# First pass of a fused state-space and feed-forward kernel: another order of wide and narrow weight blocks

### Which function is being tuned?

```python
# u: (4, 4096, 2048)
x = u + ln(ssm(ln(u)))                 # 32 complex states, scan along the 4096 tokens, + D*u
W = (wq - 128.0) * scale[:, None]      # gate, up: (5632, 2048); down: (2048, 5632)
h = silu(ln(x) @ Wg.T) * (ln(x) @ Wu.T)
out = x + ln(h @ Wd.T)
```

### What does the change do?

Pass 0 gets 24 narrow slots at its start instead of 22. From slot 24 on, the 20 wide blocks and the 24 repeated narrow ones take turns instead of following each other. FRONT, BUS and BACK of the second and third group, and the first down weights, get new slots. The second group's apply moves behind the SiLU of the slot after the norm, its transposes come two slots after the statistics instead of three, and its sums use other PSUM banks, which takes a wait away. The places of the weight buffers come from a search for the least recently read free buffer. The 1 MB load of the down scales (`sdrep`) is issued after the second group's `x1` stores, no longer ahead of the lead's.

```diff
-ENTER = 22
+ENTER = 24
-FRONT = (None, (0, 1, 2, 3), (20, 21, 23, 24, 26, 27, 30, 31),
+FRONT = (None, (0, 2, 4, 5), (20, 22, 24, 25, 28, 29, 34, 35),
-BUS = (None, (4, 7), (24, 28, 30, 35), ...
-BACK = (None, (11, 13), (32, 35, 39, 42), ...
+BUS = (None, (4, 8), (26, 31, 34, 40), ...
+BACK = (None, (12, 15), (36, 40, 44, 48), ...
+A_SOON = (False, True, False, False, False)
+A_TR = (None, 2, 3, 3, 3)
-WD0_ISSUE = ((43, 48, 51, 54), ...
-WD0_CONV = ((48, 53, 57, 61), ...
+WD0_ISSUE = ((49, 53, 57, 59), ...
+WD0_CONV = ((54, 58, 62, 64), ...
 def slot(p, i):
     if i < ENTER:
         return i, 0, 256
-    if i < HB:
-        return i, 0, NTOK
-    return i - HB, 256, NTOK
+    m = i - ENTER
+    twos = (m * ENTER) // HB
+    if ((m + 1) * ENTER) // HB > twos:
+        return twos, 256, NTOK
+    return ENTER + m - twos, 0, NTOK
 def places():
+    until = ({2: slot_of(24), 3: slot_of(32)},
+             {2: slot_of(28), 3: slot_of(36), 4: slot_of(40)})
+    ...
+            free = [x for x in range(7) if n < until[k].get(x, NS[0])
+                    and (x < 5 or n >= LATE)]
+            x = min(free, key=lambda x: (read.get(x, -1), x))
+LATE = 47
 def sum_bank(q, c):
-        return ps[c] if q == 0 else ps[s5_base(q) + c % 2]
+        if q == 0:
+            return ps[c]
+        return ps[7 - c % 2] if q == 1 else ps[s5_base(q) + c % 2]
 # SyncE
             u_tile(1, j)
-        q_.dma_start(sdrep[:, :], d_in["sd"]).then_inc(sd_in, 16)
         for k in range(LEAD):
             x1_store(0, k)
...
             x1_store(1, k)
+
+        q_.dma_start(sdrep[:, :], d_in["sd"]).then_inc(sd_in, 16)
 # ScalarE, step(q, s, late)
+            if late == A_SOON[q]:
+                for j in range(2 * no):
+                    if s == fr[j] + (1 if late else 2):
+                        apply_a(q, j)
 # TensorE, insert(q, s, half)
-                    if s == fr[j] + 3:
-                        if j == 2:
-                            t.wait_ge(sum_ev, sums_through(blk0(q)))
+                    if s == fr[j] + A_TR[q]:
                         transposes(q, tj["a", fi0(q) + j], ...
```

More of the change, by code:

```diff
@@ L36 @@
 LEAD = GN[0]
-ENTER = 22
+ENTER = 24
 NS = (HB + ENTER, HB, HB, HB)
 S0 = tuple(sum(NS[:i]) for i in range(NP))
-FRONT = (None, (0, 1, 2, 3), (20, 21, 23, 24, 26, 27, 30, 31),
+FRONT = (None, (0, 2, 4, 5), (20, 22, 24, 25, 28, 29, 34, 35),
          (6, 7, 10, 11, 13, 14, 17, 18), (6, 7, 10, 11, 13, 14, 17, 18))
-BUS = (None, (4, 7), (24, 28, 30, 35), (10, 16, 17, 23), (10, 16, 17, 23))
-BACK = (None, (11, 13), (32, 35, 39, 42), (20, 23, 27, 30),
+BUS = (None, (4, 8), (26, 31, 34, 40), (10, 16, 17, 23), (10, 16, 17, 23))
+BACK = (None, (12, 15), (36, 40, 44, 48), (20, 23, 27, 30),
         (20, 23, 27, 30))
+A_SOON = (False, True, False, False, False)
+A_TR = (None, 2, 3, 3, 3)
 QD = 2
 XQD = 3
-WD0_ISSUE = ((43, 48, 51, 54), (31, 35, 38, 41), (31, 35, 38, 41), ())
-WD0_CONV = ((48, 53, 57, 61), (35, 39, 42, 44), (35, 39, 42, 44), ())
+WD0_ISSUE = ((49, 53, 57, 59), (31, 35, 38, 41), (31, 35, 38, 41), ())
+WD0_CONV = ((54, 58, 62, 64), (35, 39, 42, 44), (35, 39, 42, 44), ())
 X1_AT = (14, 18, 22, 26)
@@ L69, in slot, with slot_of @@
         return i, 0, 256
-    if i < HB:
-        return i, 0, NTOK
-    return i - HB, 256, NTOK
+    m = i - ENTER
[3 more added lines that the diff above has]
+    return ENTER + m - twos, 0, NTOK
 def hb_done(p, hb):
-    return S0[p] + hb + 1 + (HB if p == 0 and hb < ENTER else 0)
+    return S0[p] + 1 + max(i for i in range(NS[p]) if slot(p, i)[0] == hb)
+def slot_of(hb):
+    return next(i for i in range(ENTER, NS[0]) if slot(0, i)[0] == hb
+                and slot(0, i)[1] == 0)
 def places():
[L82 to L100, removed]
+    until = ({2: slot_of(24), 3: slot_of(32)},
+             {2: slot_of(28), 3: slot_of(36), 4: slot_of(40)})
+    at = []
+    for k in range(2):
+        read, mine = {}, []
+        for n in range(NS[0]):
+            free = [x for x in range(7) if n < until[k].get(x, NS[0])
+                    and (x < 5 or n >= LATE)]
+            x = min(free, key=lambda x: (read.get(x, -1), x))
+            read[x] = n
+            mine.append(x)
+        at.append(mine)
+    gate, up = at
+    for n in range(NS[0], S0[-1] + NS[-1]):
+        gate.append((1, 4, 0)[(n - NS[0]) % 3])
+        i = (n - NS[0]) % HB
+        up.append((0, 1, 4)[i % 3] if i < HB - 4 else (i + 1) % 2)
     return gate, up
+LATE = 47
 SPLIT = 4
@@ L407, in build_program @@
         for j in (2, 3):
-            if s == FRONT[1][j] + 3:
+            if s == FRONT[1][j] + A_TR[1]:
                 tj["a", fi0(1) + j] = len(tj)
@@ L1080, in step @@
             no, fr, bk = GN[q], FRONT[q], BACK[q]
+            if late == A_SOON[q]:
+                for j in range(2 * no):
+                    if s == fr[j] + (1 if late else 2):
+                        apply_a(q, j)
             if not late:
-                for j in range(2 * no):
-                    if s == fr[j] + 2:
-                        apply_a(q, j)
                 for k in range(no):
@@ L1087, in step @@
                         apply_x(GO[q] + k)
-            else:
+            if late:
                 for j in ((2, 3) if q < QD else ()):
-                    if s == fr[j] + 3:
+                    if s == fr[j] + A_TR[q]:
                         evac_a(q, j)
```

### Where does the old version spend its time?

One profiled execution on the slowest core, in us unless ns is written; L12 is line 12 of the kernel. 1 busy time (PEld: TensorE's weight loads), 2 busy tenths in 40 slices (PEclk: granted clock), 3 DMA queues, 4 the chain that ended last, 5 costly groups with the idle time before them and its releaser, 6 DMA issues.

```text
span 1950.5 us, 26014 instructions; the slowest of 8 cores (1945.6 to 1950.5 us)
## 1 busy us (share of the span) xinstructions
PE 1886.0 (97%) x9690; PEld 949.2 (49%) x9854; DVE 687.4 (35%) x1066; ACT 295.8 (15%) x347; POOL 401.6 (21%) x662
## 2 busy tenths in 40 slices
PE   2899999999999999999999999999999999999998
PEld 2784447754444444444444444444444444444444
DVE  7464455213224446312224445521322211110224
ACT  5423213100013211100002221110001100000002
POOL 6442224300012313210002232311001111110002
PEclk8899999999999999999999999999999999999999
DMA  9997749934268656854419764784432755542333
GB/s 269 319 319 238 197 172 314 409 127 159 102 224 305 205 155 212 289 210 159 161 59 351 227 205 156 253 285 166 159 126 91 271 176 197 173 151 84 149 149 117
DMA packets 122219, 394.46 MB, mean 202 GB/s; under 512 B 51056, under 2 KB 51056, under 8 KB 104560
## 3 DMA queue, kind: packets, MB, share of 16 engines
q0 software_dynamic: 66528, 297.30, 44.3%
q1 hardware_dynamic: 55568, 95.48, 15.4%
HBM read 204.79 MB, written 33.55 MB: 122 GB/s over the span
## 4 chain that ended last, share of the span: by engine, by line
PE 94%; DMA 3%; DVE 2%; issue 1%; DVEq 0%; ACT 0%; POOL 0%; POOLq 0%; ACTq 0%; SPq 0%
PE ps L1447 30%; PE ps L1433 30%; PE ps L1478 29%; DMA arena<-wu 1%; PE ps L1496 1%; PE ps L1265 1%; DMA x1sp<-arena 1%; DMA arena<-u 1%; PE ps L1243 1%; PE ps L1300 1%; DVE arena L1594 1%; PE ps L1508 0%; PE ps L1185 0%; PE ps L1280 0%; DVE arena L1645 0%
## 5 line engine op out<-in xcount | busy, mean ns | idle before, releaser
L1447 PE MATMUL ps<-arena 128*128 128x512 bf16 (+2 forms) x3120 | 633.5, 354 | 8.6 <-DMA arena<-wu 4.7
L1433 PE MATMUL ps<-arena 128*128 128x512 bf16 (+2 forms) x3117 | 634.4, 355 | 6.7 <-DVE arena L1846 3.4
L1478 PE MATMUL ps<-arena 128*128 128x512 bf16 x2586 | 567.3, 379 | 2.8
L1433 PEld LDWEIGHTS ps<-arena 128*128 128x128 bf16 x3168 | 307.9, 98 | 302.6 <-issue 4.5
L1447 PEld LDWEIGHTS ps<-arena 128*128 128x128 bf16 x3168 | 306.9, 98 | 303.6 <-issue 7.6
L1478 PEld LDWEIGHTS ps<-arena 128*128 128x128 bf16 x2640 | 258.3, 98 | 311.3
L1846 DVE SCALAR_TENSOR_TENSOR arena<-ps,arena 128x512 bf16<-128x512 f32 (+1 forms) x198 | 136.8, 691 | 701.7 <-PE ps L1447 701.6
L1155 ACT ACTIVATE arena<-ps,arena 128x512 bf16<-128x512 f32 (+1 forms) x198 | 126.5, 639 | 1434.6 <-PE ps L1433 1434.6
L805 POOL DMA_DIRECT2D arena<-wu x198 | 110.7, 559 | 583.0 <-PE ps L1447 458.4
L1855 DVE TENSOR_SCALAR arena<-arena 128x5632 bf16<-128x5632 bf16 x60 | 97.5, 1626 | 326.3 <-DMA arena<-wd 326.3
L796 POOL DMA_DIRECT2D arena<-wg x198 | 112.5, 568 | 434.4 <-PE ps L1433 425.9
(11 more groups left out here) (164 smaller groups left out, 546.7 us busy)
## 6 DMA issues: line engine op xcount, KB each, us to landing
arena<-wg POOLq DMA_DIRECT2D x198, 512.0 KB, 4.4
arena<-wu POOLq DMA_DIRECT2D x198, 512.0 KB, 4.6
arena<-wd POOLq DMA_DIRECT2D x60, 1408.0 KB, 5.9
arena<-uprev SPq DMA_DIRECT2D x16, 1024.0 KB, 10.7
arena<-u SPq DMA_DIRECT2D x16, 1024.0 KB, 11.5
x1sp<-arena SPq DMA_DIRECT2D x16, 1024.0 KB, 6.1
arena<-x1sp SPq DMA_DIRECT2D x16, 1024.0 KB, 7.6
out<-arena SPq DMA_DIRECT2D x12, 1024.0 KB, 5.5
```

Of the source, the lines that this page charges most:

```text
L1433: mm = t.matmul(ffn_bank(p, 2 * i)[:, d0:c1 - c0], wgb[gb][:, kt * 128:(kt + 1) * 128], xnt[p % 2][:, kt * NTOK + c0 + d0: kt * NTOK + c1] ...
L1447: mm = t.matmul(ffn_bank(p, 2 * i + 1)[:, d0:c1 - c0], wub[ub][:, kt * 128:(kt + 1) * 128], xnt[p % 2][:, kt * NTOK + c0 + d0: kt * NTOK + ...
L1478: mm = t.matmul(s2_bank_ap(p, dg, ti), Hbuf[:, hb * NTOK + ti * 128: hb * NTOK + (ti + 1) * 128], wdp[r][:, o * 512:(o + 1) * 512], start= ...
```

### What were the times without the change?

| | |
|---|---|
| median of 3 runs | 1951.73 us |
| profiled execution | 1952.08 us, span 1950.5 us |
| TensorE busy | 1886.0 us (97%) |
| VectorE busy | 687.4 us (35%) |
| granted TensorE clock, mean of the slowest core | 0.993 |
| chain that ended last | PE 94%, DMA 3%, DVE 2% |
| idle of VectorE ahead of the tile statistics (L1594) | 5.4 us, 4.8 of it for `u` |

### Faster or slower?

Run time went up by 0.52%.

The changed kernel takes 1961.93 us (median of 10 runs), the kernel before 1951.5 us on the same chips; the ratio is 1.0052, with a 95% interval of 1.0042 to 1.0062. It is slower by about 10 us, where 1942 us was predicted.

A forecast was written before the change was run, and what follows sets the result against it. TensorE, busy 1886.0 of 1950.5 us, was taken to bound the kernel. Gains of 5, 1.5 and 4.7 us less a cost of 1.5, about 9.7 us off 1951.73, gave 1942 us, range 1938 to 1949.

The forecast's parts named there:

- the early gaps: Just after the lead in the first pass: about 5 of 6.1 us of TensorE waits would come back.
- a higher clock: Between 60 and 100 us: with fewer gaps the granted clock of 0.91 should rise, worth 1 to 2 us.
- the late gaps: In the 22 late narrow blocks: alternating wide and narrow blocks would remove TensorE's 4.7 us of waits for `wu`.
- the price in DMA: Longer narrow start, two more blocks read twice: 2 MB more, some 6 us of DMA time, 1 to 2 us allowed.
- new weight waits: TensorE waiting for weights because of 2 MB more reads and a longer narrow start: a loss of 1 to 2 us.
- The strongest way to a loss: DMA-limited narrow start and mixed stretch add some 15 us of weight waits, about 1956 us; chance of slower 0.04.

### Why was the prediction wrong?

**The main cause.** The DMA transposes of the third group's tiles now run while the DMA engines are still full of weight loads. They land in 18 to 32 us instead of 4.3 to 4.7, and TensorE waits for them at the state product of slot 31, up to 14.1 us on some cores, with about 2.6 us more at the lower clock after it. The time is that of the slowest core, so this outweighs a gain that every core has. It is shown by a run that cut the weight loads of slots 27 to 33 to 1/32 of their columns and changed nothing else: the transposes landed in 4.5 to 5.9 us, the wait was gone on every core, and the kernel took 1943.13 us instead of 1961.93.

**What filled the DMA engines there.** Two parts of the change together. The new buffer placement keeps gate buffer 3 and up buffers 2 and 3 in use after slot 24, so the pause of 17.6 us in the weight loads, in which the DMA share had fallen to 0.30, is gone; and the 1 MB of scales was put some 30 us ahead of the transposes. Undoing either is enough: with the scales put back the kernel took 1944.61 us, with buffers 2 and 3 given up at slot 24 it took 1945.51 us. The scales moved alone, in the kernel before, did no harm and gave back 4.1 us (1948.53 us against 1952.63 beside it).

**Right in direction, sized too high: the early gaps.** The prediction said that statistics taken in the slots in which their tiles arrive would give back about 5 of 6.1 us, and a higher clock 1 to 2. On core 4, from which these waits were read and which does not wait for the transposes, the clock between 60 and 100 us rose from 0.91 to 1.00. Of the three waits, 6.1 us in all, there remain 0.8 us for the SiLU, and there are new ones of 2.0 us for ScalarE's apply and 0.5 us for VectorE, so 2.8 us came back from the waits. The three products that ran at the lower clock behind the longest wait had taken 2.5 us more than such products take at the full clock. From the start of the first wide block in either kernel, less four narrow products of 1.75 us for the two added slots, the whole early gain is an estimated 5.8 us on core 4, and 1.3 to 5.8 us over the eight cores; only three of the eight had the clock of 0.91 in that stretch before.

One reading in it was wrong: the 1.6 us put down to a transpose's input was TensorE's wait until VectorE had read the sums out of their PSUM bank, which the other banks took away. And not the new slots alone do it: the moved scales by themselves gave 4.1 us in the kernel before.

**Right: the late gaps.** The prediction said that 4.7 us of waits for up weights in the late narrow blocks would go when wide and narrow blocks take turns. They went. With the wide blocks in one run again, and the last use of some up buffers earlier with them, waits of 7.4 to 10.5 us came back, and the kernel took 1956.13 us.

**Wrong: the price in DMA.** The step that failed is the allowance of 1 to 2 us for "new weight waits", the only cost in its sum. In its place TensorE waited up to 14.1 us for transposes and lost some 2.6 us more at the lower clock. The prediction looked for the cost only where TensorE waits for weights, and forgot the other users of the same DMA engines: the transposes, issued on SyncE's queue in the middle of the stretch whose demand was raised. The weights have buffers ahead of their use, and no core of the changed kernel waits 1 us for them; the transposes had a fixed slot for their use, and a landing much above 21 us made TensorE wait. The moved scales were counted as a gain where they left, and not as a load where they went. The strongest way to a loss was seen as waits for weights and priced at 1956 us; the direction was right, and the wait was another.

**Wrong: one sum for eight cores.** The forecast of 1942 us fits the best cores (1940.2 to 1942.4 us). The same program gave 1958.6 us on another core of the same execution, and only that one sets the time.

**Why loads and transposes are late together.** The Trainium skill, page "DMA: Bandwidth & Descriptors", section "Queues, rings and completion order", says that each DMA engine takes the queues that have work in turn, a packet at a time. The trace fits this, though it does not show the turns themselves: transposes from SyncE's queue and loads from GpSimd's are late together (30.4 and 21 to 25 us on one core) and on time together (4.3 and 3.5 to 4.2 us). The Trainium skill, page "Advanced Engine Details and Errata", section "X-Bar Transpose (TRN2)", says that transposing DMAs are as fast as regular ones. Here that holds in the lull, where a transpose of a 512 KB tile landed in 4.3 us and a 512 KB load in 3.5 to 4.2, and not in a crowd: while transposes and loads ran together core 2 moved 119 to 147 GB/s at a share of 1.24 to 1.29, after 407 GB/s at 1.07 without transposes, and the measurement decides.

**Open.** Why the same program lands its transposes in 18 us on one core and 32 on another, and on other cores in other executions, was not found. One reading fits the numbers but was only argued: a wide and a narrow block together take 10.4 us and load 4 times 512 KB, about 200 GB/s. While transposes hold the engines below that, the queue grows instead of draining; at 205 GB/s, as with the scales put back, it just drains. Giving the state product a later slot, with everything else kept, was not tried; with the wide blocks in one run it came some 14 us later, and transposes of 12.7 to 24.5 us cost no wait.

### What carries over to other kernels?

Before weight loads are spread over a quiet stretch, look up what else uses the quiet: a DMA with a fixed consumer slot, like a transpose, may live on the lull that the old order happened to leave. A moved load has to be priced where it arrives too. Here it arrived at a DMA share above 1, and its price was many times its own transfer time. And a gain on some cores is worth nothing if one core of eight falls into a wait: read the spans and the waits of all cores, before the change too.

### What was not expected of the hardware?

Two DMA transposes and ordinary loads slow each other far beyond the sum of their bytes: at a share above 1.2 the core moved 119 to 147 GB/s, against 400 GB/s just ahead of it, and a 512 KB weight load took 21 to 25 us to land instead of about 4. The step is steep as well: 1 MB more ahead of the transposes, 2.6 us of transfer at 400 GB/s, moved their landing from 13.5 to 30.4 us on one core, and from 8.5 to 16.9 us to 18.2 to 32.0 us over the eight cores (one execution of each kernel).
